# The last phase of a sandwich block: normalisation moved to ScalarE, and the residual added by the transfer to the output

**Profiler page.** The page is one execution under the profiler, slowest core; times in us unless marked ns, Lnnn a source line. Parts: engine busy times, 40 slices in busy tenths (PEclk is TensorE's granted clock), DMA queues, the critical chain, the costliest instruction groups (busy, mean ns, idle before and its releaser), DMA issues. The chain is left out here.

```text
span 2520.6 us, 46112 instructions
## 1 busy us (share of the span) xinstructions
PE 2287.5 (91%) x13826; PEld 1927.6 (76%) x13827; DVE 1639.8 (65%) x3713; ACT 1415.0 (56%) x3549; POOL 953.6 (38%) x953
## 2 busy tenths in 40 slices
PE   5999999999999999999999849799999999899997
PEld 4777777877777787777777748588878888777786
DVE  6777777777787787777777627533334444377666
ACT  4776776777676767767767623333345555423332
POOL 3443444344344444434434300566400000266563
PEclk9999999999999999999999969899999999999999
DMA  8300100010010011001000011544233333434552
GB/s 282 104 18 17 33 26 24 17 33 17 17 33 17 17 33 33 17 17 33 17 17 25 23 64 59 182 160 150 84 98 102 103 102 104 140 126 161 163 164 94
DMA packets 158372, 184.47 MB, mean 73 GB/s; under 512 B 14193, under 2 KB 143730, under 8 KB 158322
## 3 DMA queue, kind: packets, MB, share of 16 engines
q1 hardware_dynamic: 143730, 141.87, 17.5%
q0 software_dynamic: 14592, 41.96, 5.1%
HBM read 98.32 MB, written 85.46 MB: 73 GB/s over the span
## 5 line engine op out<-in xcount | busy, mean ns | idle before, releaser
L841 POOL TENSOR_TENSOR roped<-rope_c,rope_s 128x512 f32<-128x512 f32 x192 | 249.5, 1299 | 391.6 <-DVE rope_s L671 391.6
L960 PE MATMUL sh_h_ps<-sh_xT,shared_w_split 128*128 128x512 f32 x1536 | 387.5, 404 | 6.6 <-DVE sh_xT L1018 6.4
L846 POOL TENSOR_TENSOR kq<-roped,kq 128x512 fp32r<-128x512 f32 x192 | 247.4, 1289 | 319.2 <-ACT kq L461 319.2
L960 PEld LDWEIGHTS sh_h_ps<-sh_xT,shared_w_split 128*128 128x128 f32 x1536 | 291.4, 195 | 69.9 <-issue 6.8
L624 DVE TENSOR_TENSOR pT<-t_ps,pT 128x512 fp32r<-128x512 f32 (+3 forms) x512 | 232.1, 484 | 163.3 <-ACT pT L461 161.7
L312 PE MATMUL s_ps<-kq 128*128 128x512 f32 (+3 forms) x1536 | 327.3, 336 | 9.3 <-POOL kq L846 9.3
L477 ACT ACTIVATE probs<-probs,row_inv 128x512 f32<-128x512 f32 (+3 forms) x512 | 267.4, 562 | 92.6 <-DVE row_inv L638 92.6
L339 PEld LDWEIGHTS o_ps<-pT,v_split 128*128 128x128 f32 x1536 | 239.6, 190 | 88.3 <-DVE pT L624 23.4
L339 PE MATMUL o_ps<-pT,v_split 128*128 128x512 f32 (+3 forms) x1536 | 274.7, 328 | 31.5 <-DVE oT L624 15.6
L461 ACT ACTIVATE pT<-t_ps 128x512 fp32r<-128x512 f32 (+3 forms) x512 | 202.6, 436 | 135.2 <-PE t_ps L325 116.7
L468 ACT ACTIVATE probs<-s_ps,neg_max 128x512 f32<-128x512 f32 (+3 forms) x512 | 267.4, 530 | 10.9 <-DVE neg_max L630 9.5
(11 more groups left out here) (157 smaller groups left out, 3970.0 us busy)
## 6 DMA issues: line engine op xcount, KB each, us to landing
expert_rows<-filler SPq DMA_DIRECT2D x136, 128.0 KB, 1.9
e_x<-expert_rows SPq DMA_DIRECT2D x136, 128.0 KB, 2.0
expert_results<-e_y SPq DMA_DIRECT2D x136, 128.0 KB, 1.7
x_in<-_attn_hidden_states_dram SPq DMA_DIRECT2D x16, 512.0 KB, 4.0
x_res<-_attn_hidden_states_dram SPq DMA_DIRECT2D x16, 512.0 KB, 4.3
x<-yn SPq DMA_DIRECT2D x16, 512.0 KB, 3.2
xn<-wkv_in SPq DMA_DIRECT2D x16, 512.0 KB, 3.2
sh_x_in<-xn SPq DMA_DIRECT2D x16, 512.0 KB, 5.0
```

Of the source, the lines that this page charges most:

```text
L841: pool.tensor_tensor(roped[:, r, :], rope_c[:, r, :], rope_s[:, r, :], ALU.add).then_inc(rope_sum, 1)
L846: pool.tensor_tensor(kq[:, parity, j, LO, :], roped[:, r, :], kq[:, parity, j, HI, :].bitcast(F32), ALU.subtract).then_inc(kq_lo, 1)
L960: mm = pe.matmul(bank[:], w[:, a, k, m * P:(m + 1) * P], xT[:, c, k, :], start=(n == 0), stop=(n == 3 * KC - 1))
```

**Starting point.**

| | before |
|---|---|
| median of 3 runs | 2526.81 us (2518.01 to 2526.97) |
| profiled execution, its own time | 2522.28 us |
| span of its profile | 2520.6 us |
| granted TensorE clock, mean | 0.976 |
| combining phase, about 2182 us to the end: PE busy on up-, down-projection and transposes | 191.1 + 106.3 + 9.2 us |
| VectorE, ScalarE, GpSimd busy from 2381 to 2420 us (39 us, one turn) | 27.20, 11.94, 24.94 us |
| plain stores of the output | 16 of 512 KB, 2.9 us from issue to landing |
| loads of shared results, of the residual | 15 of 512 KB, 4.9 us; 16 of 512 KB, 4.2 us |

**Task.**

```python
def _layernorm(x, axis=-1, eps=1e-05):
    m = jnp.mean(x, axis=axis, keepdims=True)
    v = jnp.var(x, axis=axis, keepdims=True)
    return (x - m) / jnp.sqrt(v + eps)

def _L0_ffn_ref(x, w12, w3, shared_w1, shared_w2, shared_w3, router_w, expert_bias):
    xf = x.reshape(-1, d)
    shared = jax.nn.silu(xf @ shared_w1.T) * (xf @ shared_w2.T) @ shared_w3.T
    scores = jax.nn.sigmoid(xf @ router_w.T)
    ...
    h = jax.nn.silu(h1) * h2 * gates[:, :, None]     # 2 of 8 experts for each token
    routed = jnp.einsum('teh,edh->td', h, w3)
    return (shared + routed).reshape(b, s, d)

x = hidden_states                                    # (16, 512, 256)
x = x + _layernorm(_L0_attn_ref(_layernorm(x), Wq, Wk, Wv, Wo))      # x1 in the kernel
x = x + _layernorm(_L0_ffn_ref(_layernorm(x), ...))
```

**Patch.** The first layer's result x1 is written into the output tensor itself, and no x1 tensor remains. In the combining phase the residual is neither loaded nor added by an engine: GpSimd issues a transfer from SBUF to the output that adds to what lies there. The normalisation moves from VectorE (subtract, multiply) to ScalarE (scale and bias), in steps m = 1 and 5, and GpSimd computes the bias with two more small operations. SyncE's order is new: the load of the next shared result into buffer 0 no longer stands behind the shared network's store of the same turn, but in turn 6. The turns of SyncE are unrolled. The piece of VectorE that finishes the last block ends with its moments.

```diff
--- before.py
+++ after.py
@@ -1615,7 +1615,7 @@
             tiles(dve, step)
 
 
-def combine_phase(nc, xn2, x1, ys, shared_out, w1_s, w2_s, w3_s, ident, dest, gates, out):
+def combine_phase(nc, xn2, ys, shared_out, w1_s, w2_s, w3_s, ident, dest, gates, out):
 
     half = BLOCKS // 2
     with ExitStack() as ctx:
@@ -1629,13 +1629,14 @@
 
         from_experts = sb("c_experts", [P, 2, NT, TOP_K, C])
         from_shared = sb("c_shared", [P, 2, NT, C])
-        residual = sb("c_residual", [P, 2, NT, C])
         dest_now = sb("c_dest", [P, 2, NT, TOP_K], mybir.dt.int32)
         gate_now = sb("c_gate", [P, 2, NT, TOP_K])
         stats = sb("c_stats", [P, NT, 6])
         mv = sb("c_mv", [P, NT, 2])
         vare = sb("c_vare", [P, NT])
         rstd = sb("c_rstd", [P, NT])
+        shift = sb("c_shift", [P, NT])
+        minus_t = sb("c_minus", [P, NT])
         eps_t = sb("c_eps", [P, NT])
         mhalf_t = sb("c_mhalf", [P, NT])
 
@@ -1647,10 +1648,9 @@
         gates_ready = sem("c_gates")
         stat_ready = sem("c_stat")
         mv_ready = sem("c_mv_ready")
-        vare_ready = sem("c_vare_ready")
+        step_ready = sem("c_step_ready")
         rstd_ready = sem("c_rstd_ready")
         normed = sem("c_normed")
-        out_ready = sem("c_out_ready")
         out_stored = [sem("c_stored0"), sem("c_stored1")]
         consts = sem("c_consts")
 
@@ -1665,41 +1665,29 @@
 
         @block.sync
         def _(sp):
-            def load_residual(c, q):
-                sp.dma_start(residual[:, q], rows_of(rows(x1), c)).then_inc(loaded[q], 16)
-
-            def load_shared(c, q):
+            def load_shared(c, q, stores):
+
+                wait_if_any(sp, out_stored[q], stores * 16)
                 sp.dma_start(from_shared[:, q], rows_of(rows(shared_out), c)).then_inc(loaded[q], 16)
-
-            def store(c, q, stores):
-
-                sp.wait_ge(out_ready, c + 1)
-                sp.dma_start(rows_of(rows(out), c), residual[:, q]).then_inc(out_stored[q], 16)
-                sp.wait_ge(out_stored[q], stores * 16)
 
             def work(j, first_, last):
                 if not last:
                     shared.load(sp, j + 1)
-                if not first_:
-                    store(2 * j - 1, 1, j)
-                load_residual(2 * j + 1, 1)
-                if not last:
-                    load_shared(2 * j + 1, 1)
-                store(2 * j, 0, j + 1)
-                if not last:
-                    load_residual(2 * j + 2, 0)
-                if last:
-                    store(2 * j + 1, 1, j + 1)
-                else:
-
+                    load_shared(2 * j + 1, 1, j)
+                    late = 2 * j + 2 - half == j
+                    if not late:
+                        load_shared(2 * j + 2, 0, j + 1)
                     shared.store(sp, j)
                     shared.wait_stored(sp, j)
-                    load_shared(2 * j + 2, 0)
+                    if late:
+                        load_shared(2 * j + 2, 0, j + 1)
 
             shared.load(sp, 0)
-            load_residual(0, 0)
-            load_shared(0, 0)
-            peeled(sp, half, work)
+            load_shared(0, 0, 0)
+            for j in range(half):
+                work(j, j == 0, j == half - 1)
+            for q in range(2):
+                sp.wait_ge(out_stored[q], half * 16)
 
         @block.gpsimd
         def _(pool):
@@ -1722,15 +1710,21 @@
 
             def invert(c):
                 pool.wait_ge(mv_ready, c + 1)
-                pool.tensor_tensor(vare[:], mv[:, :, 1], eps_t[:], ALU.add).then_inc(vare_ready, 1)
-                pool.wait_ge(vare_ready, c + 1)
-                pool.tensor_tensor(rstd[:], vare[:], mhalf_t[:], ALU.pow).then_inc(rstd_ready, 1)
-
-            def add(c, q):
+                pool.tensor_tensor(vare[:], mv[:, :, 1], eps_t[:], ALU.add).then_inc(step_ready, 1)
+                pool.tensor_tensor(shift[:], mv[:, :, 0], minus_t[:], ALU.mult).then_inc(step_ready, 1)
+                pool.wait_ge(step_ready, c * 3 + 2)
+                pool.tensor_tensor(rstd[:], vare[:], mhalf_t[:], ALU.pow).then_inc(step_ready, 1)
+                pool.wait_ge(step_ready, c * 3 + 3)
+                pool.tensor_tensor(shift[:], shift[:], rstd[:], ALU.mult).then_inc(rstd_ready, 1)
+
+            def add_to_output(c, q):
+
                 pool.wait_ge(normed, c + 1)
-                pool.tensor_tensor(residual[:, q], residual[:, q], from_shared[:, q], ALU.add).then_inc(out_ready, 1)
+                pool.dma_start(rows_of(rows(out), c), from_shared[:, q],
+                               accum_op=ALU.add).then_inc(out_stored[q], 16)
 
             pool.memset(eps_t[:], EPS)
+            pool.memset(minus_t[:], -1.0)
             pool.memset(mhalf_t[:], -0.5).then_inc(consts, 1)
             pool.wait_ge(consts, 1)
             for q in range(2):
@@ -1739,10 +1733,10 @@
                 for c, q in blocks_of(nth - 2):
                     invert(c)
                     fetch(c + 2, q, nth, False)
-                    add(c, q)
-            invert(2 * half - 2)
-            add(2 * half - 2, 0)
-            invert(2 * half - 1)
+                    add_to_output(c, q)
+            for c, q in blocks_of(half - 1):
+                invert(c)
+                add_to_output(c, q)
 
         @block.tensor
         def _(pe):
@@ -1752,7 +1746,26 @@
         @block.scalar
         def _(act):
             shared.split_x_high(act, 0)
-            peeled(act, half, lambda j, first_, last: shared.scalar(act, j, last))
+
+            def normalize(c, q):
+                act.wait_ge(rstd_ready, c + 1)
+                for i in range(NT):
+                    nm = act.activation(from_shared[:, q, i, :], from_shared[:, q, i, :], ACT.Identity,
+                                        bias=shift[:, i:i + 1], scale=rstd[:, i:i + 1])
+                nm.then_inc(normed, 1)
+
+            def work(j, first_, last):
+                def between(m):
+                    if m == 1 and not first_:
+                        normalize(2 * j - 1, 1)
+                    if m == 5:
+                        normalize(2 * j, 0)
+
+                shared.scalar(act, j, last, between)
+                if last:
+                    normalize(2 * j + 1, 1)
+
+            peeled(act, half, work)
 
         @block.vector
         def _(dve):
@@ -1763,7 +1776,7 @@
                     now = gates[:, tile:tile + NT, :] if isinstance(c, int) else gates[:, bass.ds(tile, NT), :]
                     dve.tensor_copy(gate_now[:, q], now).then_inc(gates_ready, 1)
                     dve.wait_ge(gates_ready, c + 1)
-                    dve.wait_ge(loaded[q], (j + 1) * 32)
+                    dve.wait_ge(loaded[q], (j + 1) * 16)
                     dve.wait_ge(gathered[q], (j + 1) * 16 * NT * TOP_K)
                 else:
                     dve.wait_ge(added, c + 1)
@@ -1784,20 +1797,13 @@
                     ag = dve.bn_aggr(mv[:, i, :], stats[:, i, :])
                 ag.then_inc(mv_ready, 1)
 
-            def normalize(c, q):
-                dve.wait_ge(rstd_ready, c + 1)
-                for i in range(NT):
-                    nm = dve.tensor_scalar(from_shared[:, q, i, :], from_shared[:, q, i, :], mv[:, i, 0:1],
-                                           rstd[:, i:i + 1], ALU.subtract, ALU.mult)
-                nm.then_inc(normed, 1)
-
             def sum_experts_last(c, q, j):
 
                 dve.tensor_copy(gate_now[:, q], gates[:, c * NT:(c + 1) * NT, :]).then_inc(gates_ready, 1)
                 dve.wait_ge(gates_ready, c + 1)
                 dve.wait_ge(gathered[q], (j + 1) * 16 * NT * TOP_K)
 
-                dve.wait_ge(out_ready, c - 1)
+                dve.wait_ge(out_stored[q], j * 16)
                 for i in range(NT):
                     ad = dve.tensor_scalar(from_shared[:, q, i, :], from_experts[:, q, i, 0, :],
                                            gate_now[:, q, i, 0:1], None, ALU.mult)
@@ -1815,22 +1821,14 @@
                 dve.wait_ge(shared.output_ready, (j + 1) * 2)
                 dve.tensor_tensor(from_shared[:, q], from_shared[:, q], shared.output[:], ALU.add).then_inc(summed, 1)
                 moments(c, q)
-                normalize(c, q)
-                dve.wait_ge(normed, c + 1)
-                dve.wait_ge(loaded[q], (j + 1) * 32 - 16)
-                dve.tensor_tensor(residual[:, q], residual[:, q], from_shared[:, q], ALU.add).then_inc(out_ready, 1)
 
             def work(j, first_, last):
                 def between(m):
 
-                    if m == 0 and not first_:
-                        normalize(2 * j - 1, 1)
                     if m in (1, 2):
                         add_expert(2 * j, 0, j, m - 1)
                     if m == 3:
                         moments(2 * j, 0)
-                    if m == 4:
-                        normalize(2 * j, 0)
                     if m in (5, 6) and not last:
                         add_expert(2 * j + 1, 1, j, m - 5)
```

(6 more changed lines are left out.)

**Estimate beforehand.** The loop through buffer 1 was taken to set each turn of about 39 us. Seven turns gain 7 us, the hand-over some 5, the tail loses about 4: -8, thus 2519 us, 8 times in 10 between 2498 and 2542.

**Effect.** Change in run time: -0.77%.

The kernel takes 2505.77 us (median of 5 runs, 2501.11 to 2507.46) where it took 2526.81 us (now of 5 runs too, 2518.01 to 2526.97). The ratio is 0.9923, with a 95% interval of 0.9904 to 0.9942: about 19 us faster. The forecast was 2519 us, faster by 8.

The account below looks back on a forecast made before the run.

Parts of the forecast that it names:

- the loop through the odd buffer: Combining phase: VectorE's wait for buffer 1's shared result closes a loop that sets each turn of about 39 us.
- a turn gets about 1 us shorter: Combining phase: net effect on each turn of the loop, 7 us gained in seven turns.
- GpSimd's add (2.42) and the store (2.94): Last gather to expert add: replaced by an issue of about 1.07 us and an adding transfer estimated at 5.9.
- One load less: Last gather to expert add: dropping one of two loads, taken as one behind the other, saves about 2.5 us.
- The longer inverse: On the loop: GpSimd's two added small operations cost about 0.8 us.
- a net of near 0: Last gather to expert add: add and load removed, issue, slower transfer and small operations put in, balance near 0.
- The expert adds, no longer beside GpSimd's add: VectorE's expert adds go from 4.44 towards 1.67 us; of these 2.8 about 1 lies on the loop.
- the hand-over to the last turn: Start of the last turn: gains some 5 us, as the shared store no longer stands behind an output store.
- the tail: End of the kernel: loses about 4 us, as the last block ends in a slower transfer.
- ScalarE hides the normalisation: Combining phase: normalising on ScalarE, busy 12 of 39 us, hides almost wholly.

**Why the prediction was right, and where it was too small.**

In each turn of the combining phase one even and one odd block are finished. VectorE adds the expert rows of the even block in steps 1 and 2 of the turn's eight steps and those of the odd block in steps 5 and 6, each time once the shared network's result for that block has been loaded.

**The main cause.** The combining phase was held back by these two loads, and the change takes both out of the way. The odd block's load was issued 0.46 us behind a residual load, ran beside it and held VectorE at step 5; the even block's load came behind the shared network's store and could hold it at step 1. TensorE's wait for VectorE's low split falls from 22.2 to 6.4 us and the eight turns from 313.65 to 290.04 us. What is left of these 23.6 us is mostly the clock: TensorE's matmuls are busy for 282.5 us in the turns instead of 289.1, mostly because in three of them, after a wait for VectorE, the granted clock had fallen (0.96 over the turn, 1.00 after the change). That earlier loads suffice was shown by a kernel with only the two shared loads issued earlier, SyncE's turns unrolled for it, and the residual load, GpSimd's adds, the plain store and VectorE's normalisation kept: it took 2500.28 us beside 2521.91 (ratio 0.9909; the change itself 0.9923). With the odd load alone ahead the ratio was 1.0008, with the even one alone early 0.9962. In the other direction, one useless 512 KB load put back ahead of the odd load in the changed kernel cost it some 17 us (2521.19 us, ratio to the kernel before 0.9992).

**Right: the direction, the range, and where the loop lies.** The prediction named the loop through the odd buffer (moments, gathers, add, store, load, expert add) as what sets a turn, and forecast 2519 us with 2498 to 2542; 2505.77 was measured. The range is 44 us wide; the forecast gain of 8 us is under half of the measured one, and several of its terms were wrong and partly cancelled.

**Mis-sized: a turn gets about 1 us shorter.** Turns 2 to 5 got 2.8 to 3.6 us shorter (39.3 to 36.1 on average). The loop of turn 5 went from 39.57 to 36.16 us:
- GpSimd's add (2.42) and the store (2.94) were to give way to an issue (1.07) and a transfer of 5.9 us: 1.6 us longer. From the end of the gathers to the issue of the shared load it is 6.04 us instead of 6.17, thus 0.1 shorter. The transfer does land after 5.9 us, but counted from the start of its issue, so the prediction had the issue twice; and about 0.8 us of the residual load's issue and of gaps went too.
- One load less was to give 2.5 us and gave 1.5: from the issue of the shared load to the expert add it is 4.14 us, where it was 5.67. The two loads had run side by side, not one behind the other.
- The longer inverse was to cost 0.8 us and costs 0.5. These three were to be a net of near 0 and are a gain of 1.2.
- The expert adds, no longer beside GpSimd's add, were to give about 1 us of the loop. From the first of them to the next moments it was 12.17 us and is 10.60: 1.6. But the collision is not all of it, as the clock had also fallen in that turn. In two turns of the kernel before that had the collision at full clock the stretch took 11.8 and 12.0 us; with the even adds cut to one channel and no collision it took 12.1 to 12.2 us in the three turns with the lower clock, and 10.6 in three at full clock.
- The eight gathers take 10.66 us instead of 11.34, which the prediction did not have.

**Missed: the even load, and the clock.** The prediction saw one loop only. In turn 1 of the kernel before, the even load held VectorE for 3.94 us at step 1 and the turn took 41.1 us; after the change it takes 37.1. More than these 4 us hang on it. With the odd load alone put first, five of eight turns took 40.9 to 41.5 us, and VectorE waited 4.1 to 4.6 us in each for the even load: shortening the loop by its load alone gave nothing. SyncE's new order for buffer 0, which takes this second wait away, entered the prediction only at the hand-over to the last turn. The 6.5 us by which TensorE's busy time falls, most of it with the clock, have no term in the prediction either.

**Right: the hand-over and the tail.** The last turn was to gain some 5 us and went from 41.0 to 35.7, the turn ahead of it from 37.6 to 36.1. The tail was to lose about 4, as the last block ends in a slower transfer, and lost 5.5: 17.3 us behind the last matmul instead of 11.8. Up to the issue of the last transfer both kernels take about 8.5 us, so the loss lies wholly behind it: from there to the end 8.7 us instead of 3.3. Of this, the transfer itself takes 5.8 instead of 2.9; the rest passes while GpSimd ends (its closing drain takes 8.5 us). The last issues before and after, with the ends of the profiles at 2520.6 and 2499.5 us:

```profile
2517.27 0.38 SPq L1677 DMA_DIRECT2D out_dram<-c_residual  x1
...
2490.82 1.31 POOL L1723 DMA_DIRECT2D out_dram<-c_shared  x1 [2.40 <-ACT c_shared L1753]
```

**Nearly right: ScalarE hides the normalisation, but moving it alone brings nothing.** In the changed kernel TensorE still waits 0.43 to 0.47 us for VectorE at step 1 in turns 1 to 6; in turn 5, VectorE's product waited 1.81 us for ScalarE's SiLU, which had come right behind the normalisation. Alone, in the kernel before, the move took the kernel to 2536.94 us beside 2522.88 (ratio 1.0061), with a wait of 2.6 to 3.0 us for the even load in six turns. That VectorE and GpSimd had shifted against each other is an argument; no run shows it.

**Not told apart: GpSimd's add beside VectorE's.** The collision is real (an expert add of 1.67 us takes 4.2 to 4.5) and lies on the loop. With the even residual adds cut to one channel, and every load in its old place, the kernel took 2506.05 us beside 2522.88 (ratio 0.9930), nearly as much as the whole change; that also sent the even store out some 2 us earlier. In the trace of that kernel, turns without a collision still took 39.3 to 39.7 us where the odd load held VectorE for about 3 us, so a long turn does not need the collision. Holding the even add back until VectorE had finished the odd block gave 1.0014, but it moved the collision to step 2. With all adds kept and both loads early the gain was there in full, but the expert adds then took 493 ns, so that the collisions had gone with the waits. A useless add of GpSimd beside VectorE in the changed kernel gave 2509.16 us (ratio to the kernel before 0.9942, which does not differ clearly from 0.9923).

**Open.** The change was not run without SyncE's new order, nor the adding transfer alone, nor the unrolled turns alone. So what the residual load, GpSimd's adds and the transfer each share in the 19 us is not known; shown is that issuing the two loads earlier suffices, that cutting the even adds gives nearly as much, and that the gain of the changed kernel goes when its odd load comes late. Why the even load alone early gave 0.4%, where almost nothing was expected, is only argued: its eight gathers take 10.4 us in turns 2 to 6, instead of 11.3.

**What to carry to other kernels.**

When the chain of waits shows one loop, look for a second wait nearly as late before pricing the first: a turn that differs from the others (here the first full one, 41.1 us beside 38.9 to 39.6) can show it. In a fixed issue order, put the load that an engine will wait for ahead of loads and stores that are not yet needed; here that alone gave as much as the whole change (ratio 0.9909 beside 0.9923): it kept a wait of 5.4 us in the last turn, but also the tail of 11.8 us instead of 17.3. An experiment that takes away one of two such waits can measure nothing (1.0008) or under half of the effect (0.9962), and that is no proof against it; take both away. Price a wait of TensorE above its own length: here some 5 of the 23.6 us lay in matmuls that had run at a lower granted clock behind such waits.

**What was not expected of the hardware.**

- GpSimd's 128 x 1024 add (2.4 us) beside VectorE's expert add (two operands in SBUF) lengthens it from 1.67 to 4.2 to 4.5 us, by about the whole length of GpSimd's operation, and a 128 x 512 subtraction from 0.68 to 3.52. The Trainium skill, "SBUF — State Buffer", section "Who interferes with whom", says that a VectorE instruction with two SBUF inputs contends with a GpSimd instruction that reads SBUF, and that the port pair which the two share is an exclusive lock. The trace agrees in size where GpSimd's operation lies within the four expert adds; where GpSimd had begun 1.0 us ahead of them, the group grew by 1.0 us only (2.70), and 1.2 us of GpSimd's 2.27 were left when it began.
- An adding transfer of 512 KB from SBUF to memory lands 5.9 us after the start of its issue on GpSimd, a plain store of the same size 2.9 us after its issue on SyncE.
- A store's time went with what was issued just ahead of it: in the kernel before and the one with the odd load first, the shared network's store landed after 4.85 to 6.35 us where a residual load had gone out 0.5 to 0.6 us earlier, and after 2.9 to 3.0 us where 3 us or more lay between (2391.65 to the next issue behind it at 2394.61, for one).
- After a wait of 2.9 us TensorE ran at a granted clock of 0.50, and its next twelve down-projection matmuls took 2.93 us instead of 1.70. In turns 1 to 7 of the changed kernel, whose waits for VectorE's split are 1.2 us at most, the granted clock was 1.00 throughout. The length of the longest wait does not tell alone: in the kernel before the clock was 0.96 over turns 3, 5 and 7, with waits of 1.9, 2.2 and 3.7 us, and 1.00 over turns 1, 2, 4 and 6, with waits of 2.5, 1.9, 2.2 and 1.8 us.
